# Respacing the shared expert's products over the routed slots, with one slot less and padding rows not gathered

### Which function is being tuned?

```python
def ffn(xt):                                   # xt: [2048, 1024], one core's tokens
    gates = softmax(xt @ Wg.T)                 # 16 experts
    scores, inds = top_k(gates, 2)
    scores = scores / sum(scores)
    h = silu(xt @ We_gate[e].T) * (xt @ We_up[e].T)        # hidden size 512, e in inds
    y = sum over the two experts of scores * (h @ We_down[e].T)
    shared = silu(xt @ Ws_gate.T) * (xt @ Ws_up.T) @ Ws_down.T   # hidden size 2048
    return y + sigmoid(xt @ Wsg.T) * shared

x = x + 0.5 * ffn(layernorm(x))
x = x + linear_attention(layernorm(x))         # 16 heads, feature map elu + 1, not causal
x = x + 0.5 * ffn(layernorm(x))
```

### Which lines change?

- Block 47 is left out. At most 47 blocks can hold rows, so 47 slots remain, and the lanes take the blocks 0 to 15, 46 down to 31, and 16 to 30.
- The units of the shared expert in the slots are spaced anew. In f = 0 the first 3 slots have two units (before, 6), the next 38 have one (before, 32), and 6 have none (before, 10). In f = 1 the first 8 have two (before, 13), the next 35 one (before, 25), and 4 have none (before, 10). The counts ahead of the slots stay.
- Padding rows carry the token number 2048, which is out of bounds, and the gather skips them. GpSimd sets the three `xg` buffers to zero once for each layer.
- The four loads of `wsd` follow the last unit as before; those that no slot is left for are asked for behind the loop.
- The attention weights `wv` are asked for behind the first three gathers of `y_d` in place of ahead of them, and `wq` inside the attention, at c == 4, in place of right behind those gathers.

```diff
-NSLOT = LANES * STEPS
+LSTEPS = (16, 16, 15)
+NSLOT = 47
+NBLK = 48
+NYS = (24, 23)
...
-S_SLOT = ([2] * 6 + [1] * 32 + [0] * 10, [2] * 13 + [1] * 25 + [0] * 10)
+S_SLOT = ([2] * 3 + [1] * 38 + [0] * 6, [2] * 8 + [1] * 35 + [0] * 4)
...
-    return (step, NSLOT - 1 - step, STEPS + step)[p % LANES]
+    return (step, NSLOT - 1 - step, 16 + step)[p % LANES]
...
+    xg3 = at("xg3", WK + 13312, [128, 3 * D], BF16)
...
-                e.tensor_scalar(same[:, :], pb[5][:, 48:96], 128.0, None, op0=ALU.mult).then_inc(s_rt, 1)
+                e.tensor_scalar(same[:, :], pb[5][:, 48:96], 128.0, float(T), op0=ALU.mult,
+                                op1=ALU.add).then_inc(s_rt, 1)
...
             def rows_in(f, p):
+                if p == 0:
+                    e.wait_ge(s_xz, f + 1)
                 if p >= LANES:
                     e.wait_ge(s_bx, f * NSLOT + p - LANES + 1)
                 b = blk(p)
                 e.indirect_dma_start(out=xg[p % 3][:, :], out_offset=None, in_=xn_d[:, :],
-                                     in_offset=bass.IndirectOffsetOnAxis(ap=tok[:, b:b + 1], axis=0)
-                                     ).then_inc(d_xg[p % 3], 16)
+                                     in_offset=bass.IndirectOffsetOnAxis(ap=tok[:, b:b + 1], axis=0),
+                                     bounds_check=last_tok, oob_is_err=False).then_inc(d_xg[p % 3], 16)
...
                     e.wait_ge(s_o, 32)
+                    e.wait_ge(d_x2s[4], 32)
                 else:
                     e.wait_ge(s_nx, 16)
+                e.memset(xg3[:, :], 0.0).then_inc(s_xz, 1)
...
-                        q = slice(sent * 4096, sent * 4096 + 4096)
-                        e.dma_start(wsd[:, q], Wsd_d[:, q]).then_inc(d_wsd, 16)
+                        load_wsd(sent)
                         sent += 1
+                for q in range(sent, 4):
+                    load_wsd(q)
...
-            e.iota(iotaC[:, :], pattern=[[0, 2], [1, 16]], base=0, channel_multiplier=0,
+            e.iota(iotaC[:, :], pattern=[[0, 2], [1, 16]], base=-NCH, channel_multiplier=0,
...
-            e.wait_ge(s_u, NSLOT)
-            e.dma_start(wv.rearrange("p k o -> p (k o)"), Wv_d[:, :]).then_inc(d_wv, 16)
             for q in range(3):
                 gather(0, q)
-            e.dma_start(wq.rearrange("p k o -> p (k o)"), Wq_d[:, :]).then_inc(d_wq, 16)
+            e.dma_start(wv.rearrange("p k o -> p (k o)"), Wv_d[:, :]).then_inc(d_wv, 16)
...
                 if c + 2 < NCH:
                     rstd(1, c + 2)
+                if c == 4:
+                    e.dma_start(wq.rearrange("p k o -> p (k o)"), Wq_d[:, :]).then_inc(d_wq, 16)
```

More of the change, by code:

```diff
@@ L213, in build @@
         s_lg, s_rt, s_rk = sem("s_lg"), sem("s_rt"), sem("s_rk")
+        s_xz = sem("s_xz")
         s_ir, s_bh, s_tk = sem("s_ir"), sem("s_bh"), sem("s_tk")
@@ L263, in landed @@
             if l == 0:
-                return 16 * (f * (STEPS + 1) + step + 2)
-            return 16 * (f * STEPS + step + 1)
+                return 16 * (f * 17 + step + 2)
+            return 16 * (f * LSTEPS[l] + step + 1)
         @block.tensor
@@ L332, in bxt @@
                 g = f * NSLOT + p
-                e.wait_ge(d_xg[p % 3], 16 * (f * 16 + p // 3 + 1))
+                e.wait_ge(d_xg[p % 3], 16 * (f * LSTEPS[p % 3] + p // 3 + 1))
                 wait(e, s_bxe, g)
@@ L668, in blocks @@
                         e.wait_ge(s_d, 2 * (g - 1) + 1)
-                        wait(e, d_ys[(p - 1) % 2], 16 * (f * 24 + (p - 1) // 2))
+                        wait(e, d_ys[(p - 1) % 2], 16 * (f * NYS[(p - 1) % 2] + (p - 1) // 2))
                         e.activation(half(ysb[(p - 1) % 2], 0), pb[4][:, :], AF.Copy).then_inc(s_y0, 1)
@@ L765, in norm @@
                     if c == 0:
-                        e.wait_ge(d_ys[0], 16 * 24)
-                        e.wait_ge(d_ys[1], 16 * 24)
+                        e.wait_ge(d_ys[0], 16 * NYS[0])
+                        e.wait_ge(d_ys[1], 16 * NYS[1])
                     if c >= 2:
@@ L806, in route @@
                     for l in range(LANES):
[L807 to L810, removed]
+                        e.wait_ge(d_gt[l], landed(0, l, LSTEPS[l] - 1))
+                        e.wait_ge(d_up[l], landed(0, l, LSTEPS[l] - 1))
+                        e.wait_ge(d_dn[l], landed(0, l, LSTEPS[l] - 1))
+                        e.wait_ge(d_xg[l], 16 * LSTEPS[l])
                 else:
@@ L908, in route @@
                 e.wait_ge(s_rt, b + 37)
-                e.tensor_tensor(same[:, 1:32], eb[:, 1:32], eb[:, 0:31], op=ALU.is_equal).then_inc(s_rt, 1)
+                e.tensor_tensor(same[:, 1:31], eb[:, 1:31], eb[:, 0:30], op=ALU.is_equal).then_inc(s_rt, 1)
                 e.tensor_scalar(same[:, 0:1], eb[:, 0:1], 0.0, None, op0=ALU.is_equal).then_inc(s_rt, 1)
-                e.tensor_tensor(same[:, 32:47], eb[:, 32:47], eb[:, 33:48], op=ALU.is_equal).then_inc(s_rt, 1)
+                e.tensor_tensor(same[:, 31:47], eb[:, 31:47], eb[:, 32:48], op=ALU.is_equal).then_inc(s_rt, 1)
                 e.wait_ge(s_rt, b + 38)
@@ L1158, in _ @@
             last_row = e.to_reg(NEXP * 128 - 1)
+            last_tok = e.to_reg(T - 1)
             def rstd(n, c):
@@ L1248, in dispatch @@
                     rows_in(f, p)
-                e.wait_ge(d_gt[0], 16 * (f * (STEPS + 1) + 1))
+                e.wait_ge(d_gt[0], 16 * (f * 17 + 1))
                 load_gate(f, 0)
-                e.wait_ge(d_up[0], 16 * (f * (STEPS + 1) + 1))
+                e.wait_ge(d_up[0], 16 * (f * 17 + 1))
                 load_up(f, 0)
-                e.wait_ge(d_dn[0], 16 * (f * (STEPS + 1) + 1))
+                e.wait_ge(d_dn[0], 16 * (f * 17 + 1))
                 load_down(f, 0)
@@ L1260, in dispatch, with load_wsd @@
                 ss_after(f, 16, S_PRE[f])
+            def load_wsd(i):
+                q = slice(i * 4096, i * 4096 + 4096)
+                e.dma_start(wsd[:, q], Wsd_d[:, q]).then_inc(d_wsd, 16)
             def blocks(f):
@@ L1287, in gather @@
                     e.wait_ge(s_d, 2 * NSLOT * (f + 1))
-                    e.wait_ge(d_ys[0], 16 * 24 * (f + 1))
-                    e.wait_ge(d_ys[1], 16 * 24 * (f + 1))
+                    e.wait_ge(d_ys[0], 16 * NYS[0] * (f + 1))
+                    e.wait_ge(d_ys[1], 16 * NYS[1] * (f + 1))
                 if q >= 3:
@@ L1462, in _ @@
                     for l in range(LANES):
-                        e.wait_ge(d_xg[l], 16 * STEPS)
+                        e.wait_ge(d_xg[l], 16 * LSTEPS[l])
                 if c >= 1:
```

### What does the profiler show before the change?

How to read it: one execution, slowest core, us unless ns; L and a number is a source line. 1 busy time by engine, 2 the same in 40 slices (tenths; PEclk the granted TensorE clock), 3 DMA queues, 4 the chain that set the end, 5 groups by cost and what they waited for, 6 DMA issues and landing times.

```text
span 1952.8 us, 26110 instructions; the slowest of 8 cores (1924.1 to 1952.8 us)
## 1 busy us (share of the span) xinstructions
PE 1652.8 (85%) x8642; PEld 769.9 (39%) x8642; DVE 694.2 (36%) x1049; ACT 459.3 (24%) x672; POOL 611.3 (31%) x651
## 2 busy tenths in 40 slices
PE   5879999999996484999987778799998899665996
PEld 2434444444442132444433334344444444222442
DVE  4361222222221015776646665422222222111345
ACT  1212222222221011322363322122222232111000
POOL 3213233443443112343342212333343344231122
PEclk9778888999997596999988988899999999887998
DMA  9817686899799987444162336448569978997688
GB/s 234 181 48 138 133 160 129 171 200 217 177 191 189 174 201 212 151 134 149 65 151 92 108 92 194 97 97 185 118 143 172 197 156 173 199 197 146 194 255 273
DMA packets 100975, 316.94 MB, mean 162 GB/s; under 512 B 37104, under 2 KB 37104, under 8 KB 86640
## 3 DMA queue, kind: packets, MB, share of 16 engines
q0 software_dynamic: 65712, 196.25, 54.1%
q1 hardware_dynamic: 35136, 119.03, 17.2%
HBM read 777.59 MB, written 83.89 MB: 441 GB/s over the span
## 4 chain that ended last, share of the span: by engine, by line
PE 62%; DMA 25%; DVE 5%; issue 4%; another core or an unknown queue 2%; ACT 2%; POOL 1%; SPq 0%; DVEq 0%; ACTq 0%; POOLq 0%
PE pb L322 10%; PE pb L327 10%; DMA xg<-xn_d,tok 8%; PE pb L372 7%; PE pb L356 7%; PE pb L350 7%; DMA wup<-WuA,idx 6%; PE pb L422 5%; DMA out<-xin 4%; PE pb L435 3%; PE pb L446 3%; DMA yg<-y_d,posi 3%; PE pb L485 2%; PE pb L338 2%
## 5 line engine op out<-in xcount | busy, mean ns | idle before, releaser
L322 PE MATMUL pb<-xnT,ss 128*128 128x512 bf16 x1024 | 265.0, 406 | 4.6 <-DMA ss<-Ss_d 4.6
L327 PE MATMUL pb<-xnT,ss 128*128 128x512 bf16 x1024 | 258.3, 398 | 1.2 <-DVE hsh L787 1.1
L422 PE MATMUL pb<-wsd,hsh 128*128 128x512 bf16 x1024 | 227.9, 383 | 8.6 <-DVE xin L979 8.2
L356 PE MATMUL pb<-wup,xgT 128*128 128x512 bf16 x768 | 197.9, 404 | 27.0 <-DMA wup<-WuA,idx 27.0
L350 PE MATMUL pb<-wgt,xgT 128*128 128x512 bf16 x768 | 197.7, 404 | 26.4 <-DMA wgt<-WgA,idx 23.2
L787 DVE TENSOR_TENSOR hsh<-ssg,pb 128x512 bf16<-128x512 bf16 x128 | 88.0, 688 | 360.1 <-PE pb L327 355.1
L1181 POOL DMA_INDIRECT wgt<-WgA,idx x94 | 93.2, 991 | 353.8 <-PE pb L350 343.6
L372 PE MATMUL pb<-wdn,hT 128*128 128x512 bf16 x768 | 202.3, 411 | 0.0
L937 DVE TENSOR_TENSOR ht<-sg,pb 128x512 bf16<-128x512 bf16 x96 | 66.1, 688 | 351.4 <-PE pb L356 343.7
L650 ACT ACTIVATE ssg<-pb 128x512 bf16<-128x512 f32 x128 | 76.4, 597 | 373.0 <-PE pb L322 364.9
L665 ACT ACTIVATE xgT<-pb 128x1024 bf16<-128x1024 bf16 x96 | 98.2, 1023 | 276.2 <-PE pb L338 276.2
(11 more groups left out here) (166 smaller groups left out, 1755.9 us busy)
## 6 DMA issues: line engine op xcount, KB each, us to landing
y_d<-ysb SPq DMA_DIRECT2D x96, 512.0 KB
xin<-x_in SPq DMA_DIRECT2D x32, 512.0 KB, 7.3
ss<-Ss_d POOLq DMA_DIRECT2D x32, 512.0 KB, 10.8
xn_d<-xn_tok SPq DMA_DIRECT2D x32, 256.0 KB, 4.8
wsd<-Wsd_d POOLq DMA_DIRECT2D x8, 1024.0 KB, 37.1
x_d<-xin SPq DMA_DIRECT2D x16, 512.0 KB, 5.1
x1r<-x_d SPq DMA_DIRECT2D x16, 512.0 KB, 5.5
x_d<-x1r SPq DMA_DIRECT2D x16, 512.0 KB, 2.8
```

Of the source, the lines that this page charges most:

```text
L322: m = e.matmul(pb[6][:, :], ss[j % 4][:, ch(kc)], xnT[:, kc, t * 512:(t + 1) * 512], start=(kc == 0), stop=(kc == KC - 1))
L327: m = e.matmul(pb[7][:, :], ss[j % 4][:, ch(8 + kc)], xnT[:, kc, t * 512:(t + 1) * 512], start=(kc == 0), stop=(kc == KC - 1))
L356: m = e.matmul(pb[1][:, :], xgT[:, kc, :], half(wup[l], kc), start=(kc == 0), stop=(kc == KC - 1))
L422: m = e.matmul(pb[b + n][:, :], hsh[:, hc, ch(c)], wsd[:, hc * 1024 + n * 512:hc * 1024 + n * 512 + 512], start=(hc == 0), stop=(hc == 15))
```

### How long did it take before?

| | us |
|---|---|
| median of 3 runs | 1953.24 |
| lowest, highest | 1944.41, 1954.26 |
| the profiled execution, its time | 1954.43 |
| its span on the slowest core (core 4) | 1952.8 |
| spans of the 8 cores | 1924.1 to 1952.8 |

### Faster or slower?

Run time went down by 3.0%.

The kernel after took 1889.48 us as a median, against 1948.83 us for the kernel before in the same comparison: the ratio is 0.9695, with a 95% interval of 0.9645 to 0.9746. Later, on another chip, it took 1897.74 us, a ratio of 0.9656 (0.9590 to 0.9721). The ratios are what the experiments are compared by, since they stood on several chips.

The account below looks back on a forecast made before the run. Routed stages start bound by TensorE and end bound by transfers; 12.7 + 17.3 (spacing) + 13 (empty slots) + 8 (rows) + 10 (wv) = 61 us, less 8 for later wsd, gives 1900 us, range 1868 to 1930 us.

Parts of the forecast that it names:

- the slots end bound by transfers: Both routed stages: start bound by TensorE, end bound by transfers, with DMA engines at 1.02 from 1690 to 1740 us.
- the empty slot: Empty block left out of each routed stage: 5.85 us of TensorE, 7.1 us in the first; 13 us in the sum.
- the rows not gathered: Padding rows skipped in both stages: a lighter full queue, 4 us a stage, 8 us in the sum.
- the spacing: Shared units moved from early slots to late idle time: 12.7 us in the first stage, 17.3 us in the second.
- the later `wsd`: Shared down weights asked for three and five slots later in the two stages: 8 us taken off the gain.
- wv behind the gathers: After the first stage: last y_d stores no longer share with the wv load; 10 us of 16.3 counted.
- The other side: wsd lands some 30 us after the last slot in both stages, eating the whole gain: 1965 us; slower given 0.04.

### Why was the prediction right, and where its sum was not?

**The main cause.** The kernel became faster by 3 to 3.5%, and the largest part of that, about half, is that the padding rows are no longer gathered, so that the software DMA queue has less to do and TensorE waits less for what comes through it. With the skipping alone, the kernel before fell from a median of 1961 us to 1932 us, ratio 0.9837. The interval is wide (0.9710 to 0.9964), but the mean span of the eight cores says the same with less scatter: 1944.2 us before, 1912.2 us with the skipping (1910.8 to 1913.2 us in three runs), and 1887.4 us for the whole change (on another chip, where before had 1944.1 us). With the padding rows gathered again and all else as after, the kernel lost 27 to 35 us. The mean queue time over the cores (the share of the queue times the span) fell from 1086 us before to 1024 us after.

**Right: the time, and that the slots end bound by transfers.** 1900 us was forecast with 1868 to 1930 us, and 1889.48 us measured. TensorE's waits for row gathers fell on the average core from 74.8 to 43.4 us. But the sum was not right term by term: the rows were priced too low and the empty slot too high for the average core, the two errors went in opposite directions, and the total hides it. That it came so near is in part luck.

**Wrong: what the rows not gathered are worth.** The prediction gave them 4 us a stage, 8 us in all, because most belong to empty blocks in early slots "where nothing waits for them". Measured: 32 us on the average core when only they are skipped, 27 to 35 us of the kernel's time when they are put back. Two steps failed. First, the prediction gives its 4 us without a working and does not ask what it costs that all padding rows read one row, token 0. When the kernel before gathered the same number of rows and bytes from 120 different rows, its average core was about 20 us quicker and the slowest took about 0.992 of the time. So more than half of the cost of the padding rows on the average core, and about half on the slowest, is that they all read one row; the rest is the reads as such. Second, the early slots do depend on the queue. From 250 to 350 us TensorE was busy for 90.8 of 100 us on the average core with the padding rows gathered, and for 97.9 and 96.7 us in two runs without them. The prediction judged by the early stretch of core 4 (TensorE busy throughout, DMA at 0.73). Cores 4 and 5 were those with the lowest clock there, 0.82, where cores 0 and 3 had 0.95 and 0.98 and a DMA share of 0.89 and 0.84; in the trace of after, at a clock of 1.00, the DMA share of cores 4 and 5 was 0.81 and 0.96 in place of 0.73 and 0.85. One unusual core was taken for all.

**Nearly right on the average core, little on the slowest: the spacing.** Forecast were 30 us less 8 us for the later `wsd` (the shared down weights), 22 us net. Put alone into the kernel before, the new spacing took 18 us off the average core, but 7 us off the slowest, which sets the time (0.9965, 0.9932 to 0.9997). Taken out of the kernel after, it gave back 15 to 22 us. The mechanism was seen rightly, but by the waits both terms were too small: with 47 slots the spacing takes 44.4 us of waits for rows and weights away from the average core, and TensorE then waits 37.6 us for `wsd`, where 8 us were counted.

**Right: wv behind the gathers.** 10 us were forecast. With the attention weights `wv` and `wq` asked for early again, the hand-over from the last slot to the first keys product went from 42.8 to 53.6 us and the kernel lost 12 to 20 us. The last `y_d` store took 14.05 us on the chain of core 3 with `wv` under way and 2.86 us without. The Trainium skill, DMA: Bandwidth & Descriptors, section Queues, rings and completion order, says that each engine goes round the queues that have work, a packet at a time; by that rule a store on another queue is slowed by a weight load of GpSimd's, and the trace agrees with it (14.05 against 2.86 us).

**Right in size, for another reason: the slot.** The prediction priced it as 13 us of TensorE. With 48 slots in the kernel after, 16 to 24 us were given back. TensorE is indeed busy for 11 to 13 us less on the average core without the slot, but it waits longer, above all for `wsd`: 37.6 us with 47 slots against 15.9 us with 48. The mean span of the cores did not gain by it (1885.3 us with 48 slots and 1887.4 us with 47, on different chips; on a third chip the kernel after had 1873.9 us, so a gain of some us is not excluded). What moved is the slowest core: the lanes' new border gave core 1 two sets of expert weights less (197.31 to 191.02 MB) and core 4 two more (187.88 to 194.16 MB), and core 1, the slowest with 48 slots, went from 1921.6 to 1888.2 us while core 4 went from 1844.6 to 1889.3 us. For another seed of tokens this part can turn out otherwise; that was not tried.

**The other side did not come.** It was set at `wsd` landing 30 us late in both stages and eating the gain. It did land late: on core 3 TensorE waited 16.4 us for it in the first stage and 26.5 us in the second. But the slots ahead of it had become shorter by more.

**Still open.** By the kernel's time the parts put back one at a time add up to more than the whole (70 to 101 us of 59 to 67 us), and each of these runs has its own slowest core. On the average core they make 15 + 26 + 12 - 2 = 51 us of 57 us against the repeated kernel after, but 105 us of 65 us against the first one (1873.9 us). The kernel after never ran on the chip of these four runs, so whether the parts overlap stays open. On one chip with their own base, the skipping and the spacing alone took 32 and 18 us off the average core. TensorE's busy time fell too, by 36 us on six cores, with a clock of 0.925 in place of 0.914; what part of the gain is the clock was not separated from the waits. Where in the chip the repeated reads of one row lose their time, no run shows.

### What carries over to other kernels?

Padding of a gather should be skipped, or at least be spread over many rows: pointing it at row 0 cost time twice here, once for the reads and about as much again because they all read one place. Work moved from early to late slots fills idle time only as long as no load waits for the last of that work; here the buffer of `wsd` came free with the last shared unit, and 38 of 44 us gained came back as that wait. An empty step at the end can be such hiding time: with it the wait was 16 us. Where the time is that of the slowest of several cores, look at the mean of the cores beside it: the spacing alone was worth 7 us by the slowest and 18 us by the mean. Where a program runs on several cores with data of their own, a term should be checked on at least two cores before it goes into a sum, and the loads counted for each core.

### What did the runs show of the hardware that was not expected?

- Gathering one and the same 2 KB row for all the padding is slow. Spreading the 4096 such rows of a core over 120 rows, with the same packets and bytes, took about 20 us off the average core of the kernel before (1944.2 to 1923.7 us, same chip). The queue time on the mean core was 1062 us with 120 rows. With one row it was 1120 us on the same chip in a kernel with another spacing, and 1086 us in the kernel with the same spacing on another chip; worked out from the two, an estimate of (1120 - 1062) x 16 / 4096 = 0.23 us or (1086 - 1062) x 16 / 4096 = 0.09 us of an engine for each row. In the kernel after the same pair gave 1111 against 1072 us for 3840 rows, 0.16 us each, on two chips. The Trainium skill, DMA: Bandwidth & Descriptors, section Latency and other measured facts, has the nearest thing, HBM copies that lose rate when their rows lie a large power of two apart; it names no case of one address, and no run here varies the pitch.
- Rows that the bounds check drops still count as packets: 64688 packets with them skipped and with them gathered, and 194.16 against 202.01 MB. The bytes left out are just the rows' own, 3840 x 2 KB. Queue time falls all the same, from 1111 us to 1024 and 1043 us on the mean core.
- The DMA engines can be busier and move less: a share of 0.92 and 163 GB/s with the padding rows, 0.85 and 170 GB/s without, in the same 100 us of core 0. Two more kernels, on one chip, say the same: 0.91 and 166 GB/s in the kernel before with the new spacing, 0.85 and 173 GB/s with the rows skipped. The DMA share alone does not tell how much work is getting done.
